# One table of routing weights, a deeper ring of u and of the linear half, and the second layer one step further behind

## The diff under test

The unscaled copy of the transposed routing weights (wT32) goes away. The products with b2 read the scaled table wTs (times -1/64) instead, and GpSimd scales b2 by -64 once, at step 8 of body 1. The ring u has 7 buffers instead of 6 and is indexed by the tile's number over all blocks; the ring lin has 4 instead of 3 and no longer shares its tensor with the weight buffers. Y_LAG is 5 instead of 4, which also moves block_out and the store of a block one step later.

```diff
-RING, LRING, WRING = 6, 3, 6
+RING, LRING, WRING = 7, 4, 6
...
-TILE_LAG, Y_LAG = 2, 4
+TILE_LAG, Y_LAG = 2, 5
...
-        wT32 = [sb(f"wT32{i}", [EXPERTS, COLS], f32) for i in range(2)]
         wTs = [sb(f"wTs{i}", [EXPERTS, COLS], f32) for i in range(2)]
...
-        lring = sb("lring", [128, 2 * LRING * COLS], f32)
+        lring = sb("lring", [128, LRING * COLS], f32)
...
-        wring = sb("wring", [128, (WRING - LRING) * COLS], f32)
-        wb = [lring[:, COLS * i:COLS * i + COLS] for i in range(LRING, 2 * LRING)]
-        wb += [wring[:, COLS * i:COLS * i + COLS] for i in range(WRING - LRING)]
+        wring = sb("wring", [128, WRING * COLS], f32)
+        wb = [wring[:, COLS * i:COLS * i + COLS] for i in range(WRING)]
...
-        c_wT = Signal("c_wT", 2)
+        c_wT = Signal("c_wT")
+        b2_ready = Signal("b2_ready")
...
-                            pe.wait_ge(*c_wT.at(b3, 0))
+                            pe.wait_ge(*c_wT.at(b3))
+                            if b3 == 0:
+                                pe.wait_ge(b2_ready.sem, 1)
...
-                                mm(o, slot_cols(wT32[b3 % 2], s), b2[:],
+                                mm(o, slot_cols(wTs[b3 % 2], s), b2[:],
...
-                            S.copy(wT32[cp][:], B_M[0:EXPERTS, 0:COLS]).then_inc(c_wT.sem, 1)
                             S.activation(wTs[cp][:], B_M[0:EXPERTS, 0:COLS], ACT.Copy, scale=-1.0 / WSCALE
                                          ).then_inc(c_wT.sem, 1)
...
+                    if k == 1 and t == 8:
+                        pool.wait_ge(ld_ffn.sem, 16 * 2)
+                        G.tensor_scalar(b2[:], b2[:], -WSCALE, 1.0, ALU.mult, ALU.mult).then_inc(b2_ready.sem, 1)
...
-                V.scalar_tensor_tensor(u[t % RING][:], u[t % RING][:], GLU_MAX, wb[slot][:], ALU.min, ALU.mult
+                V.scalar_tensor_tensor(u[(TILES * b + t) % RING][:], u[(TILES * b + t) % RING][:], GLU_MAX, wb[slot][:], ALU.min, ALU.mult
                                        ).then_inc(d_p.sem, 1)
```

More of the change, by code:

```diff
@@ L388, in misc_jobs @@
                 Cs = {10: [("pr0", c_proj, 0), ("pr1", c_proj, 1)], 12: [("tT0", c_tT, 0), ("tT1", c_tT, 2)],
-                      13: [("gate", c_gate, 0)], 15: [("wT", c_wT, 1)]}
+                      13: [("gate", c_gate, 0)], 15: [("wT", c_wT, 0)]}
                 jobs += [(name, k - 1, sig, i) for name, sig, i in Cs.get(t, [])]
@@ L471, in spread_weights @@
             def spread_weights(b):
-                sp.wait_ge(*c_wT.at(b, 1))
+                sp.wait_ge(*c_wT.at(b))
                 sp.dma_start(a["w_rows"][b % 2], wTs[b % 2][:]).then_inc(w_spread.sem, 16)
@@ L644, in body @@
                             o = (B_Y0, B_Y1)[s // 2][:, 192 * (s % 2):192 * (s % 2) + 192]
-                            last = mm(o, slot_cols(u[t3 % RING][:, :], s), w2[:, t3, :], start=False,
+                            last = mm(o, slot_cols(u[(TILES * b3 + t3) % RING][:, :], s), w2[:, t3, :], start=False,
                                       stop=t3 == TILES - 1, skip_group_check=True)
@@ L705, in body @@
                         sc.wait_ge(*d_y_ps.at(d, f - RING))
-                        S.activation(u[f % RING][:], B_G[:, 0:COLS], ACT.Gelu_apprx_sigmoid, scale=1.0 / WSCALE
+                        S.activation(u[(TILES * d + f) % RING][:], B_G[:, 0:COLS], ACT.Gelu_apprx_sigmoid, scale=1.0 / WSCALE
                                      ).then_inc(d_u.sem, 1)
@@ L1284, in tile @@
                 ve.wait_ge(*d_p.at(b, t))
-                V.scalar_tensor_tensor(u[t % RING][:], lin[t % LRING][:], (LIMIT + 1.0) * WSCALE, u[t % RING][:],
+                V.scalar_tensor_tensor(u[(TILES * b + t) % RING][:], lin[t % LRING][:], (LIMIT + 1.0) * WSCALE, u[(TILES * b + t) % RING][:],
                                        ALU.subtract, ALU.mult).then_inc(d_act.sem, 1)
```

## What the kernel has to compute

```python
h = tok_pool(x)                         # softmax over pairs of tokens
h = h + attn(layernorm(h))              # 12 heads, quantised, integer softmax
h = h + ffn(layernorm(h))

def ffn(x):                             # 16 experts, top 4, 192 -> 2*192 -> 192
    t = rmsnorm(x) * scale
    g = t @ gate_w.T + gate_b
    vals, idx = top_k(g, 4); w = softmax(vals) / 4
    full_w = zeros(T, 16); full_w[rows, idx] = w
    h = einsum('th,ehf->tef', t, w1) + b1
    glu, lin = split(h); glu = min(glu, 7); lin = clip(lin, -7, 7)
    h = glu * sigmoid(1.702 * glu) * (lin + 1)
    y = einsum('tei,eih->teh', h, w2) + b2
    return x + einsum('teh,te->th', y, full_w) * 4
```

## The kernel as it stood

| what | value |
|---|---|
| median of 3 runs | 597.62 us (596.41 to 600.32) |
| the profiled execution | 599.15 us; span of its slowest core 597.3 us |
| TensorE matmul busy | 426.0 us (71%) |
| VectorE busy | 450.6 us (75%) |
| ScalarE busy | 394.4 us (66%) |
| GpSimd busy | 170.9 us (29%) |
| 200 to 250 us: PE, DVE, ACT busy | 43.91, 42.09, 42.29 us |
| 350 to 400 us: PE, DVE, ACT busy | 46.05, 44.43, 47.81 us |
| 450 to 500 us: PE, DVE, ACT busy | 49.43, 33.63, 38.37 us |
| 550 us to the end: PE, DVE, ACT busy | 42.23, 17.80, 25.29 us |

### One profiled run, no edit

How to read it: one execution, slowest core, us unless ns; L and a number is a source line. 1 busy time by engine, 2 the same in 40 slices (tenths; PEclk the granted TensorE clock), 3 DMA queues, 4 the chain that set the end, 5 groups by cost and what they waited for, 6 DMA issues and landing times.

```text
span 597.3 us, 7839 instructions; the slowest of 8 cores (590.3 to 597.3 us)
## 1 busy us (share of the span) xinstructions
PE 426.0 (71%) x2460; PEld 281.0 (47%) x2460; DVE 450.6 (75%) x734; ACT 394.4 (66%) x764; POOL 170.9 (29%) x189
## 2 busy tenths in 40 slices
PE   1359144358332779999567899985879996789996
PEld 1124012124111336666345566753657774557775
DVE  6736997979998588989976989898598846453442
ACT  1048567677762779998647799983777774445662
POOL 1360893956646040305101103232030402000000
PEclk9999999999555779999879899987998999799999
DMA  6510631112300051231001442310034120034210
GB/s 146 117 42 2 197 105 53 54 53 53 91 1 0 2 119 55 53 54 28 13 1 29 78 89 53 54 42 0 1 79 116 54 94 1 2 85 132 73 50 19
DMA packets 24693, 34.22 MB, mean 57 GB/s; under 512 B 5770, under 2 KB 22090, under 8 KB 24522
## 3 DMA queue, kind: packets, MB, share of 16 engines
q1 hardware_dynamic: 23596, 33.46, 22.4%
q10 hardware_dynamic: 1056, 0.26, 0.2%
HBM read 32.42 MB, written 1.28 MB: 56 GB/s over the span
## 4 chain that ended last, share of the span: by engine, by line
DVE 36%; PE 34%; issue 12%; ACT 11%; DMA 3%; POOL 2%; SPq 1%; DVEq 0%; ACTq 0%; POOLq 0%
PE bank L616 16%; PE bank L645 10%; DVE q L1015 4%; DVE ee L1158 3%; DVE rsum L1160 3%; DVE pat L1178 3%; DVE uring L1281 2%; DMA lring<-w_rows 2%; DVE th L1015 2%; ACT ee L813 2%; DVE rmax L1132 2%; ACT ai L799 1%; PE bank L688 1%; DVE pf L1014 1%; DVE qr L1015 1%
## 5 line engine op out<-in xcount | busy, mean ns | idle before, releaser
L645 PE MATMUL bank<-w,uring 128*128 128x192 f32 x576 | 114.7, 339 | 0.0
L929 POOL TENSOR_SCALAR ee<-ee,rs 128x187 f32<-128x187 f32 x96 | 59.4, 637 | 164.0 <-DVE rs L1164 163.9
L645 PEld LDWEIGHTS bank<-w,uring 128*128 128x128 f32 x576 | 101.2, 199 | 7.2 <-issue 1.7
L616 PE MATMUL bank<-tT,w1h 128*128 128x384 f16 x384 | 99.6, 343 | 3.1 <-ACT ai L827 3.1
L616 PE MATMUL bank<-tT,w1l 128*128 128x384 f16 x384 | 98.5, 340 | 0.0
L1285 DVE SCALAR_TENSOR_TENSOR uring<-lring,uring 128x384 f32<-128x384 f32 x96 | 54.0, 563 | 27.6 <-ACT lring L786 19.9
L784 ACT ACTIVATE lring<-bank,lift 128x384 f32<-128x384 f32 x96 | 55.5, 579 | 26.1 <-PE bank L616 23.6
L616 PE MATMUL bank<-tT,w1hR 128*128 128x384 f16 x192 | 65.4, 340 | 0.0
L706 ACT ACTIVATE uring<-bank 128x384 f32<-128x384 f32 x96 | 46.3, 483 | 26.2 <-PE bank L616 26.2
L786 ACT ACTIVATE lring<-lring,roof 128x384 f32<-128x384 f32 x96 | 59.0, 615 | 3.1
L799 ACT ACTIVATE ai<-ai,nmax 128x187 f16<-128x187 f16 x144 | 51.6, 440 | 6.1 <-DVE nmax L1015 6.1
(11 more groups left out here) (183 smaller groups left out, 798.7 us busy)
## 6 DMA issues: line engine op xcount, KB each, us to landing
lring<-w_rows SPq DMA_DIRECT2D x96, 96.0 KB, 3.2
wring<-w_rows SPq DMA_DIRECT2D x96, 96.0 KB, 3.0
lring<-in_w SPq DMA_DIRECT2D x4, 768.0 KB, 5.5
uring<-in_w SPq DMA_DIRECT2D x4, 768.0 KB, 4.9
w<-in_w SPq DMA_DIRECT2D x1, 2304.0 KB, 10.8
x<-in_x SPq DMA_DIRECT2D x8, 192.0 KB
ee<-in_wqk SPq DMA_DIRECT2D x1, 960.0 KB, 7.3
out<-res SPq DMA_DIRECT2D x8, 96.0 KB
```

Source lines behind the costliest of these rows:

```text
L616: last = mm(ps[:, 0:COLS], w[:, col:col + 128], T[:, j, :], start=n == 0, stop=n == 4)
L645: last = mm(o, slot_cols(u[t3 % RING][:, :], s), w2[:, t3, :], start=False, stop=t3 == TILES - 1, skip_group_check=True)
L929: last = G.tensor_scalar(ee[:, i, :], ee[:, i, :], rs4[:, i:i + 1], 1.0, ALU.mult, ALU.mult)
```

## Expected

The prediction took the expert layers to be bound by TensorE and VectorE in turn, coupled through ScalarE. Its terms, -1.1 - 0.7 + 1.5 - 1, made about -1.3 us, giving 596.3 us, range 591.5 to 600.5 us.

## Measured

Run time went up by 1.3%.

With the change the kernel takes 606.71 us (median of 4 runs, 604.86 to 609.64), against 597.52 us before (median of 4): the ratio is 1.0132 (95% interval 1.008 to 1.0185), slower by 1.3% and clear of the noise. Ratios in this document are formed over the fast runs of both kernels and are not the quotient of two medians, which is 1.0154 here. The profiled execution took 609.64 us, and its slowest core has a span of 607.8 us.

A forecast was written before the change was run, and what follows sets the result against it.

The forecast's parts named there:

- the wait grows to about 5 us: Second block change: TensorE's wait for the emptied banks grows from 2.78 to about 5 us, block_out standing behind the softmax power.
- these terms: Second block: TensorE starts near 343.3 instead of 336.63, with about 3 us more products to do meanwhile.
- this costs only 0.5 to 1 us net at each of two changes: Second and third block changes: net loss some 0.5 to 1 us each, VectorE being the busy engine there; +1.5 in the sum.
- The rival in the prediction: Second and third block changes: longer bank waits come through in full, 3 us each, holding back ScalarE, then VectorE; about 602 us.
- the fourth block wins about 1 us: Fourth block change: no softmax is left there, so the later block_out wins about 1 us.
- the copy that is gone gives 1.1 us: ScalarE, ahead of the scaled table: one 16x384 copy per block removed, 0.38 us each, about 1.1 us over three block changes.
- the fourth linear buffer 0.5 to 1 us: ScalarE's 2.2 us wait for a buffer of the linear half: at most 2.2 us won, likely 0.5 to 1.
- TensorE waits for VectorE in this part only at the three block changes: Expert layers: TensorE waits for VectorE just at the three block changes, 6.3 us in all, for the emptied banks.
- the total work stays: Whole kernel: total work stays, and the end is a queue of TensorE products either way.

## Afterwards

### Why the prediction was wrong

The main cause of the outcome: the kernel took 606.71 us against 597.52 because raising the lag of the second layer from 4 to 5 moved block_out, VectorE's emptying of the output banks, to behind a part of the softmax of 4.6 us (the softmax power) and one more tile in VectorE's order, and TensorE, which cannot start the next block's products with b2 and w2 without the banks, stopped for 4.3 and 4.9 us at two of the three block changes, where it had stopped for 2.8 and 1.9 (slowest cores), and came back at a granted clock of 0.50 and 0.51. With block_out alone put back, and the products with w2 still five steps behind, the kernel took 0.9946 times the time before (0.9906 to 0.9986), with the whole change 1.0132 times; with block_out alone moved behind the softmax power in the kernel before, and no lag, it took 1.0176 times.

- **That the lag moves block_out behind the softmax power, and that the wait grows to about 5 us.** The move is right, and 4.32 us in the second block is near. The size is partly luck. The prediction let TensorE start 6.7 us later than before (343.3 against 336.63) and do about 3 us of work more; with the old wait of 2.78 these terms give about 6.5 us. Its start was too late: it put block_out's 0.85 us behind a tile that ended at 342.8 in the kernel before, which had done block_out ahead of that tile already (and 342.8 and 0.85 make 343.65, not 343.3). TensorE restarted at 344.07, on a core that ran 1.2 us later than the one that was read before (tile 2 ended at 337.03 against 335.85), so at 342.9 by the same clock. And TensorE ran out of work later than the terms say, at 338.6 against 336.9 by that clock; 0.95 us of it was a wait for ScalarE.
- **That this costs only 0.5 to 1 us net at each of two changes, since VectorE is the busy engine there.** This is the step that failed. The costs were 4.3 and 6.0 us between the medians of the cores, 4.6 and 5.6 on their average. VectorE was busy during the wait, but it worked off inputs that were there already. Its later work hangs on ScalarE's square, and ScalarE's on TensorE's scores and products of the steps before, and all of that stood behind TensorE's wait: ScalarE was idle for 6.09 us, and some ten us after TensorE's restart VectorE ran out of inputs and waited 4.76 us for the square, against 2.09 before. The prediction also put the clock behind the pause at nothing. Twelve products took 2.28 + 2.29 us at a granted 0.50; with block_out put back, and no pause, the same twelve took 1.24 + 1.24 at the full clock. On the average of the cores the clock took 1.9 and 2.4 us more than before in the 12 us behind the two waits (an estimate from the granted clock), and the waits themselves grew by 1.9 and 3.5. The products of tile 6 started at 348.92 against 343.72 before; less the 1.2 us by which the core was late, that is 4.0 us, where about 1 was forecast.
- **The rival in the prediction, that the longer waits come through in full, 3 us each, and give about 602 us.** This was nearer, and even so too small: by the averages over the cores the growth of the waits came through in full, and the lower clock behind them came on top.
- **That the fourth block wins about 1 us, with no softmax left.** Right: 1.1 us on the average of the cores (2.3 between the medians, a less certain figure). The average wait for the banks fell from 1.9 to 1.4 us there. With block_out put back, where five of the eight cores did not wait at all, the average gain was 3.2 us.
- **That the copy that is gone gives 1.1 us and the fourth linear buffer 0.5 to 1 us.** Neither shown nor ruled out in the time: with the lag back at 4 and the rest as changed the ratio was 0.9988 (0.995 to 1.0026), from 3.0 us less to 1.6 more. The waits did shrink: the copy that stood 0.38 us ahead of the scaled table is no longer executed, and ScalarE's wait for VectorE's tile fell from 2.2 to 0.6 us.
- **That TensorE waits for VectorE in this part only at the three block changes.** Not so. Once the expert layers run, from 198 us on, it also waited 6.45, 6.80 and 6.86 us in the kernel before for VectorE's split of the next block's input. In the changed kernel these waits are 6.50, 6.85 and 6.86 us, so this error did not move the forecast.
- **That the total work stays.** Right: TensorE's busy time went from 426.0 to 426.5 us, VectorE's from 450.6 to 449.2.

What the lag was meant to do, it did with block_out left in its place: TensorE's wait for the banks was gone at the second and third block on all cores, and the kernel was 3.3 us faster than before (by the interval 0.8 to 5.7).

### What to carry to other kernels

In a kernel whose engines run fixed programs in steps, a lag is also a place in each engine's order: when a constant moves a short job by one step, list what now stands ahead of it and who waits for it. A short job that frees what another engine needs (here 0.9 us of emptying banks) belongs ahead of the long pass, even if its own engine then waits a little for its input: with block_out put back VectorE waited 2.13 us for TensorE's last product and the kernel was faster, and with block_out behind the pass TensorE waited 4.3 us for VectorE and it was slower. And a wait isn't free because another engine is fully busy during it: follow that engine's next inputs back, and see whether they pass through the engine that stopped.

### What was not expected of the hardware

- A pause of TensorE cost more than its length here. After 4.32 us idle the granted clock was 0.50 for the next 5 us, and twelve products took 4.57 us; with block_out put back, and so no pause in the same place, it was 1.00 from 339 to 354 us, and they took 2.48. After the 2.78 us pause of the kernel before, it was 0.66 from 337 to 342 us, so the shorter pause had a lower clock behind it too.
- An engine's idle time on a transfer can be harmless. With the store of the block's output four steps later in the changed kernel, VectorE's wait for the routing weights fell from 21.0 us to 13.2 us on the slowest cores, and nothing was won: the ratio to the kernel before was 1.0179, against 1.0132 for the change as it was.
- VectorE does not pass over a job. In the changed kernel block_out's input was complete at 336.72 us and it started at 343.20, behind seven instructions that started at 336.95 and later and had nothing to do with it. The Trainium skill, "PSUM — Partial Sum Buffer", Engine vs sequencer instructions, says that VectorE's and ScalarE's queues are strictly first in, first out; the trace agrees.
